# Eight adjacency loads on two DMA queues instead of one

## The edit

SyncE issues the loads of adjacency tiles 0, 2, 4 and 6 only. ScalarE issues those of tiles 1, 3, 5 and 7 on its own DMA queue, as the first instructions of its program, ahead of its first activation. The semaphores, the destinations and all consumers are the same.

```diff
             sp.dma_start(x_in[:, 0:Q, :], x[:, 0:Q, :]).then_inc(x_landed[0], 16)
             sp.dma_start(wcat[0][:, :, :], w0).then_inc(w0_landed, 16)
             sp.dma_start(x_in[:, Q:M, :], x[:, Q:M, :]).then_inc(x_landed[1], 16)
-            for k in range(M):
+            for k in range(0, M, 2):
                 sp.dma_start(A32[:, k, :], adj_t[k]).then_inc(adj_landed[k], 16)
             sp.dma_start(bias_b[:, :], bias.partition_broadcast(P)).then_inc(bias_landed, 16)
             sp.dma_start(wcat[1][:, :, :], w1).then_inc(w1_landed, 16)
...
+            for k in range(1, M, 2):
+                act.dma_start(A32[:, k, :], adj_t[k]).then_inc(adj_landed[k], 16)
             act.wait_ge(consts, 5)
             nc.scalar.activation(first_root[:, :], seed[:, :], ACT.Sqrt)
```

## What the kernel has to compute

```python
h = relu(layernorm(x))                        # x: (8, 1024, 128), one batch element per core
# first layer: Chebyshev of order 3 with the scaled Laplacian of adj
A = adj * (1 - eye(n)); dinv = 1 / sqrt(A.sum(1))
L = -(dinv[:, None] * A * dinv[None, :])      # adj: (1024, 1024) f32
T0, T1 = h, L @ h
T2 = 2 * L @ T1 - T0
x = x + T0 @ Ws[0] + T1 @ Ws[1] + T2 @ Ws[2] + bias
# second layer: three propagations with adj itself, used for both adjacencies
h = relu(layernorm(x))
P1 = adj @ h; P2 = adj @ P1; P3 = adj @ P2
x = x + sum of [h, P1, P2, P3, P1, P2, P3] times the seven slices of weight_1
```

## Where the time went without the edit

| what | value |
|---|---|
| median of 3 runs | 107.61 us (107.28 to 107.72) |
| profiled execution, slowest core (core 5), span from the first to the last instruction | 106.8 us |
| spans of the eight cores | 105.0 to 106.8 us |
| TensorE matmul busy | 87.8 us (82%) |
| VectorE, ScalarE, GpSimd busy | 62.8, 40.4, 33.3 us |
| DMA queue of all loads and stores | 3600 packets, 6.49 MB |

### Profiler output for the unedited kernel

The page is one execution under the profiler, slowest core; times in us unless marked ns, Lnnn a source line. Parts: engine busy times, 40 slices in busy tenths (PEclk is TensorE's granted clock), DMA queues, the critical chain, the costliest instruction groups (busy, mean ns, idle before and its releaser), DMA issues.

```text
span 106.8 us, 1748 instructions; the slowest of 8 cores (105.0 to 106.8 us)
## 1 busy us (share of the span) xinstructions
PE 87.8 (82%) x628; PEld 48.4 (45%) x628; DVE 62.8 (59%) x234; ACT 40.4 (38%) x95; POOL 33.3 (31%) x53
## 2 busy tenths in 40 slices
PE   0002899998608699999999999999999999999990
PEld 0000276797403122454545445455445456454870
DVE  1083999866499896478971849930463434055321
ACT  6004799951700088225252064544460304040000
POOL 2000789999999921700005243000000000000000
PEclk9999999999855555999999999999999999999999
DMA  0999999591000000000000000000000000000211
GB/s 11 230 264 295 331 319 320 94 334 45 0 0 6 0 3 0 0 0 0 6 0 3 3 0 0 0 0 0 6 0 0 0 0 0 0 0 6 98 49 49
DMA packets 3609, 6.60 MB, mean 62 GB/s; under 512 B 400, under 2 KB 2192, under 8 KB 3600
## 3 DMA queue, kind: packets, MB, share of 16 engines
q1 hardware_dynamic: 3600, 6.49, 20.8%
HBM read 5.96 MB, written 0.52 MB: 61 GB/s over the span
## 4 chain that ended last, share of the span: by engine, by line
PE 63%; DVE 13%; POOL 8%; DMA 7%; ACT 3%; issue 2%; SPq 1%; POOLq 0%
PE psY L447 31%; PE psY L453 15%; DMA A<-in_adj_dram 7%; POOL ATh L230 6%; DVE ATl L684 5%; PE psT L609 2%; PE psY L609 2%; POOL A L217 2%; PE psW L468 2%; PE psT L468 2%; PE psW L402 1%; PE psW L406 1%; PE psW L401 1%; ACT absA L282 1%; ACT ATh L330 1%
## 5 line engine op out<-in xcount | busy, mean ns | idle before, releaser
L447 PE MATMUL psY<-ATh,Zh 128*128 128x512 f16 x72 | 28.5, 396 | 0.2 <-ACT Zh L295 0.2
L447 PE MATMUL psY<-ATl,Zh 128*128 128x512 f16 x72 | 28.4, 394 | 0.0
L453 PE MATMUL psY<-ATh,Zl 128*128 128x512 f16 x72 | 18.3, 379 | 0.0
L684 DVE SCALAR_TENSOR_TENSOR ATl<-A,ascale,ATh 128x1024 f16<-128x1024 f32 x7 | 11.8, 1685 | 3.5 <-POOL ATh L230 2.1
L282 ACT ACTIVATE absA<-A,tiny 128x1024 bf16<-128x1024 f32 x8 | 9.1, 1140 | 7.5 <-DMA A<-in_adj_dram 7.5
L230 POOL TENSOR_SCALAR ATh<-A,ascale 128x1024 f16<-128x1024 f32 x7 | 11.7, 1675 | 0.5
L447 PEld LDWEIGHTS psY<-ATh,Zh 128*128 128x128 f16 x72 | 7.2, 101 | 9.3 <-ACT Zh L295 1.8
L447 PEld LDWEIGHTS psY<-ATl,Zh 128*128 128x128 f16 x72 | 7.2, 100 | 7.9 <-issue 0.8
L453 PEld LDWEIGHTS psY<-ATh,Zl 128*128 128x128 f16 x72 | 7.0, 98 | 8.3
L295 ACT ACTIVATE Zh<-psT,zrow 128x128 f16<-128x128 f32 x8 | 2.5, 363 | 14.7 <-PE psT L468 14.7
L386 PE MATMUL psW<-ident,wmax 128*1 128x128 f32 x2 | 0.6, 396 | 9.0 <-DVE wmax L689 9.0
(11 more groups left out here) (190 smaller groups left out, 170.3 us busy)
## 6 DMA issues: line engine op xcount, KB each, us to landing
A<-in_adj_dram SPq DMA_DIRECT2D x8, 512.0 KB, 10.6
x_in<-in_x_dram SPq DMA_DIRECT2D x2, 256.0 KB, 4.9
D<-in_adj_dram SPq DMA_DIRECT2D x8, 64.0 KB, 13.1
out_dram<-U SPq DMA_DIRECT2D x4, 128.0 KB, 1.8
w_in<-in_L_gnn_weight_dram SPq DMA_DIRECT2D x1, 448.0 KB, 15.8
w_in<-in_L_gnn_Ws_dram SPq DMA_DIRECT2D x1, 192.0 KB, 4.9
bias_b<-in_L_gnn_bias_dram SPq DMA_DIRECT2D x1, 64.0 KB, 14.7
```

Source lines behind the costliest of these rows:

```text
L447: nc.tensor.matmul(psY[a][:, :], Zh[p % 2][:, k, :], at[:, k, half(a)], start=(k == 0 and at is ATh), stop=False)
L453: last = nc.tensor.matmul(psY[a][:, :], Zl[p % 2][:, k, :], ATh[:, k, half(a)], start=False, stop=(k == M - 1))
L684: nc.vector.scalar_tensor_tensor(ATl[:, k, :], A32[:, k, :], ascale[:, k:k + 1], ATh[:, k, :], ALU.mult, ALU.subtract).then_inc(at_lo, 1)
```

## On the chip

The edit cost 5.9% of the run time.

The kernel takes 114.22 us (median, 113.18 to 114.48) against 107.66 us before (median with one more run than the three known ahead): the ratio is 1.0592, with a 95% interval of 1.0534 to 1.065. It is 6.6 us slower. A run's time lies about 1.7 us above the span of its slowest core (114.07 us and 112.4 us for the profiled execution of after). So the profiled execution of before, with its span of 106.8 us, was about 1 us slower than the median. That is why the two spans differ by 5.6 us and the medians by 6.6 us.

A forecast was written before the change was run, and what follows sets the result against it. The prediction took the landing of the first adjacency tile to bound the kernel where the change acts. Its terms, +1.9 +0.8 -0.5 = +2.2 us, gave 109.8 us, with a range of 107.2 to 112.2 us.

The forecast's parts named there:

- the first tile's landing starts the chain: Start of the chain of waits: tile 0's load, issued at 2.18 us, lands 7.33 us later; ScalarE idles 7.03 us for it.
- its delay passes to the end nearly whole: From tile 0's landing to the end: GpSimd hardly pauses, with later small waits of only 0.30 and 0.47 us.
- SyncE's issues bound nothing: SyncE's queue: the eight loads, median 10.6 us to land, queue for bandwidth and not for their issue.
- competition delays tile 0: DMA loads: tile 1 wholly ahead of tile 0, +1.9 us, and about four tenths of tile 3, +0.8 us.
- the 0.47 us wait for tile 1 goes away: ScalarE's wait for the second adjacency tile: it disappears, counted as -0.5 us.
- ScalarE's four issues and the later table load fit into its idle time: ScalarE at the start: its added issues and the later table load fit into its idle 7 us.
- The way to the other side: DMA queues: two draw more bandwidth, tile 0 lands no later, only the 0.47 us wait goes: 107.1 us; chance of faster 0.12.

## Afterwards

### Why the prediction was right in direction and wrong in size

**The main cause.** With four of the eight adjacency tiles on a second queue, all four passed the load that is needed first. Tile 0 landed 6.05 us later on the slowest core, at 15.56 us instead of 9.51 us, and the kernel, which starts its work on the adjacency with tile 0, went from 107.66 to 114.22 us. The DMA engines took rows (one row of a load is one DMA packet in these records) from the two queues in turn, whatever the rows' size: from 7 to 12 us 307 of ScalarE's and 322 of SyncE's (small completion writes counted in), which were 1.11 MB and 0.63 MB. Up to the end of tile 0 SyncE's queue has four loads of 128 rows (two halves of x, the first weights, tile 0), so 512 rows, but only 1.2 MB, since x's rows are 2 KB and the weights' 1.5 KB. The four odd tiles on ScalarE's queue are 512 rows too, of 4 KB each: 2.1 MB. So all four passed, and tile 0 (15.56 us) landed together with tile 7 (16.14 us), the one that is needed last.

**What shows it.** When tile 0 landed, 510 of ScalarE's 512 rows had been moved on the slowest core, and 498 to 510 on all eight cores. With the odd tiles cut into rows of 2 KB the counts from 7 to 12 us were 408 and 408, 523 of 1024 half-size rows (two tiles) had passed when tile 0 landed at 12.81 us, and the kernel took 111.75 us. With x in rows of 4 KB instead, and so fewer rows ahead of tile 0, 383 of 512 rows (three tiles) had passed when it landed at 13.38 us, and the kernel took 111.72 us. With tile 7 alone on the second queue tile 0 landed at 10.93 us and the kernel took 109.38 us, against 107.58 us for the kernel before on that chip. With both queues filled in the order of need, four tiles on each, it took 109.47 us with tile 0 at 9.59 us: so neither the second queue nor ScalarE's issuing makes the bulk of the loss, but what passes what.

**A second share, from the start.** The slowest core has more than the passing rows against it. By 7 us cores 0, 2, 4 and 6 had moved 0.81 to 0.86 MB with the change, and their neighbours 1, 3, 5 and 7 had moved 1.24 to 1.30 MB; before, all eight had moved 1.05 to 1.14 MB. Tile 0 landed 1.6 us later on the first four than on the others (15.4 against 13.8 us in the mean, 9.3 us on either before). So the mean delay over all eight cores is 5.4 us, and the cores that moved less at the start lie 0.8 us above that mean. The same split within each two neighbours shows in every other run that begins both queues at once: odd tiles in rows of 2 KB (0.55 to 0.62 against 1.16 to 1.34 MB), x in rows of 4 KB (1.08 to 1.13 against 1.40 to 1.45), tile 7 alone (0.86 to 1.06 against 1.24 to 1.44) and the order of need (0.90 to 0.96 against 1.38 to 1.44). Why one core of each two starts slower is open.

The Trainium skill, "DMA: Bandwidth & Descriptors", section "Queues, rings and completion order", says that each DMA engine goes round the queues that it has work for and switches at packet boundaries. The equal counts above agree. The same section of the Trainium skill calls packets of 9 to 17 descriptors typical; here the turns are single rows of 4, 2 and 1.5 KB. Equal counts alone do not show that, since every load here has 128 rows and turns of whole loads would give them too. The landings do: a load reports its completion sixteen times, and in the trace of after tile 1's reports follow those of the first half of x one for one, 0.16 to 0.24 us behind (6.42 and 6.21 us the first, 8.18 and 8.02 us the last). One row of 4 KB takes 0.16 us in the records; the eight rows that a load has per report would take 1.3 us (an estimate, eight times that).

**The steps of the prediction.**

- That the first tile's landing starts the chain, and that its delay passes to the end nearly whole: right. From that landing to the end of the last low part of the adjacency it was 22.43 us before (9.51 to 31.94) and 22.34 us after (15.56 to 37.90). It was 22.33 to 22.35 us with the odd tiles in rows of 2 KB, with x in rows of 4 KB and with tile 7 alone on the second queue.
- That SyncE's issues bound nothing: right. Moving half of them saved nothing; the last adjacency tile landed at 20.46 us before and at 20.01 us after.
- That competition delays tile 0, counted as tile 1 wholly and four tenths of tile 3, 2.7 us in all: this is the term that failed. The mechanism was right, the number of tiles ahead was not 1.4 but four, and the delay was 6.05 us. The 1.4 tiles are 0.7 MB, as many bytes as stood ahead of tile 0 on its own queue. So the count had two faults. It stopped where tile 0 begins, although tile 0's own 0.5 MB share the engines as well; equal bytes up to its end, 1.2 MB, would have let 2.4 tiles pass. And it shared by bytes, while the engines shared by rows, so that the queue with the smaller rows lost. The price that I took for a tile, 1.8 to 2.0 us, was not too low: 6.05 us for four tiles is 1.5 us each, the slow start included.
- That the 0.47 us wait for tile 1 goes away: it went, but the wait for the layer norm's factors behind tile 1's sums grew from 0.22 to 0.85 us, so it gave nothing: from the start of tile 0's sums to the layer norm ScalarE took 3.27 us before and 3.32 us after.
- That ScalarE's four issues and the later table load fit into its idle time: right. The issues ended at 3.39 us and the first activations by 5.1 us, and the wait that followed was still 10.47 us.
- The way to the other side, that two queues draw more bandwidth and tile 0 lands no later: it did not happen. By 12 us both kernels had moved the same 2.56 MB on their slowest cores; the rate from 7 to 12 us was higher after (347 against 298 GB/s), but less had been moved by 7 us (0.82 against 1.07 MB). The Trainium skill, "DMA: Bandwidth & Descriptors", section "Issuing engines are not separate DMA queues", says that all queues end on the same 16 DMA engines and that a second issuer saves only its time to issue. The equal bytes by 12 us, and the last tile's landing at 20.46 and 20.01 us, agree.

**What stays open.** The late second half of x (11.95 us instead of 6.76 us) was not the limit, since VectorE had finished with it 2.81 us before the sums of tile 0 came, but with x that late tile 0 could have come at most about 2.8 us earlier before VectorE's work on x became the limit. Of the 1.9 us that the order of need still costs, 0.7 us is a longer wait for tile 1, and the rest was not attributed; the uneven start of neighbouring cores is a candidate that no run tests.

### What to carry to other kernels

In all seven kernels run here the adjacency tiles of one queue landed in the order of their issue; a second queue gives that order up between the two. Its share went by rows and not by bytes, so the queue with the longer rows took the bytes (1.11 against 0.63 MB at 307 against 322 rows). Before splitting loads, count the rows on each queue up to the end of the load that is waited for first: here everything up to the same count on the other queue passed it, when both queues began at once (510 of 512 rows, 523 for 512, 383 for 384). A queue that began behind a full one did not follow that count. Where the DMA engines are already full, as here (2.56 MB by 12 us with one queue and with two), expect a second queue to change the order and not the amount, and lay the order out by need on both.

### What the runs showed of the hardware that was not expected

- Two cores that are neighbours by number fared differently. With the change, tile 0 landed at 15.3 to 15.6 us on cores 0, 2, 4 and 6 and at 13.5 to 14.0 us on cores 1, 3, 5 and 7, where it was 8.7 to 9.6 us on all eight before. With the odd tiles in packets of 2 KB the later ones of each two were cores 0, 2, 5 and 7. In both runs they are the cores that had moved less by 7 us.
- A queue that begins late starts slowly: with ScalarE's loads issued from 7.35 us, while SyncE's queue was full, their first row began to move at 11.54 us, 4.2 us later; issued at 0.80 us, when both queues were empty, it began at 2.76 us, 2.0 us later.
- With packets of 4 KB taking turns with SyncE's smaller later loads, both queues together fell to 198 GB/s from 12 to 17 us and used 77% of the engines' time (40.0 and 37.2%). Why is open.
